# Dilated attention with a low-rank FFN on one core: the order of the fill is changed in five places

## The chip, the cores and the metric

The kernel runs on one core of a Trainium2 chip. The time is device microseconds of that core for one execution. A core has five engines that run their own instruction queues and meet at semaphores: TensorE (PE in the profile, its weight loads PEld), VectorE (DVE), ScalarE (ACT), GpSimd (POOL) and SyncE (SP), which here only issues DMAs. Times below are in us from the start of the span unless something else is said.

## The reference

The input is 8 batches of 512 rows of 128 numbers. Cut to what matters:

```python
def attn(h, w_q, w_k, w_v, w_o):          # 16 heads of 64, mask: own segment of 64, or a multiple of 4 away
    q, k, v = (h @ w).reshape(B, S, H, Dh) for w in (w_q, w_k, w_v)
    scores = einsum('bqhd,bkhd->bhqk', q, k) * Dh ** -0.5 + mask
    return einsum('bhqk,bkhd->bqhd', softmax(scores), v).reshape(B, S, H * Dh) @ w_o

def ffn(h, ...):
    return h @ W.T + b + h @ (up_aux @ (lora_up @ (lora_down @ down_aux))).T

x = x + layernorm(attn(layernorm(x)))
x = x + layernorm(ffn(layernorm(x)))
```

## The kernel before

The kernel never forms q, k and v. It folds the weights first: for each head, g is the product of the head's part of w_q and w_k, and vo that of w_v and w_o. Scores are then x g x', and the output is p x vo. w_q, w_k and w_v are turned by TensorE and *centred* (their first column is taken from the others), which needs one small copy and one subtraction per half (`centre`, L1167); w_o is centred on GpSimd into `wo_c` (L514). g is scaled by its largest entry, so that it fits a pair of f16 tiles, `g_hi` and `g_lo`: VectorE takes the maximum of the four banks of g over the columns (L1184), GpSimd takes the maximum over the partitions (`partition_all_reduce`, L512), VectorE makes the scale of it, ScalarE writes g_hi and VectorE g_lo. x, too, is kept as a sum of two f16 tiles (xT_hi and xT_lo, and by class xC_hi and xC_lo).

After that the work runs in 64 steps, one for each group of two heads of a batch, eight per batch. Each function `step(i, s)` of each engine issues what that engine does at place s: the y matmuls (y = g x, `project`, L545 to L547, one call for each of two heads), scores (`scores_begin`, `scores_middle`, `scores_end`), the row maximum on VectorE from a turned copy (L1060 to L1093), a shift by that maximum, which goes through a DMA and a second set of score matmuls (`shift_class`, `shift_local`), exp on ScalarE (L945), a split of p into p_hi (ScalarE) and p_lo (GpSimd, L450), attend matmuls (L599, L616), and the output matmuls with vo (L625). The stages lag by the constants `LAG_Y` to `LAG_TAIL`: a step's scores come one place after its y, its attend matmuls four places after it. All of it is written out by hand in program order for each engine, without a scheduler; an engine that waits holds up everything behind it on its queue.

The *fill* is what runs before all stages overlap: the loads, the folding of the weights, the first steps, and between them the small matmuls of the low-rank weight (LoRA, L778 to L800), each of which waits until a bank of `work` is free (`y_copied`). TensorE also runs transposes whose result nobody reads, 11 ahead of w_q's turning and 6 ahead of w_k's (`WARM_FIRST`, `WARM_SECOND`, L729, L736). SP issues x first, then w_q, w_k, w_v and w_o, then the small copies of the normalised x by class (L366), which wait for the first norm.

Of the kernel before, what the change touches and what calls it, by code (L numbers as in the profile page):

```python
# [25 lines left out]
ACT = mybir.ActivationFunctionType  # L26
ALU = mybir.AluOpType
# [4 lines left out]
DIL = 4  # L32
# [6 lines left out]
P = 128  # L39
HG = 2  # L40
GROUPS = HEADS // HG
PAIR = 2 * GROUPS

LAG_Y, LAG_S, LAG_SHIFT, LAG_PV = 5, 6, 7, 9
# [1 line left out]
LAST_LAG = LAG_TAIL + 6  # L47

WARM_FIRST, WARM_SECOND = 11, 6  # L50

G_LOAD, G_STATS, G_NORM, G_CLASS, G_XT, G_XV = 0, 0, 2, 3, 4, 5

# [44 lines left out]
def dilated_attention_lora_block(nc, x, w_q, w_k, w_v, w_o, ffn_w, ffn_b, lora_down, lora_up, down_aux, up_aux, out):  # L98
    B, S, D = x.shape
# [3 lines left out]
    NP = N_SEG // 2  # L103
    PAIRS_W = HEADS // 2
# [4 lines left out]
    TOTAL = B * GROUPS  # L109
# [3 lines left out]
    with ExitStack() as ctx:  # L113
# [10 lines left out]
        score = [psum(f"score{i}", [P, SC]) for i in range(2)]  # L124
        work = [psum(f"work{i}", [P, 512]) for i in range(2)]

        ident = sb("ident", [P, P])
# [9 lines left out]
        wo_sb = sb("wo_sb", [P, PAIRS_W, D])  # L138
        wqT = sb("wqT", [P, PAIRS_W, D])
        wkT = sb("wkT", [P, PAIRS_W, D])  # L140
        wvT = sb("wvT", [P, PAIRS_W, D])
        wo_c = sb("wo_c", [P, PAIRS_W, D])
# [4 lines left out]
        col0 = sb("col0", [P, 4, PAIRS_W])  # L147
# [12 lines left out]
        bias = sb("bias", [P, D])  # L160
# [3 lines left out]
        x_in = [sb(f"x_in{i}", [P, NP, D]) for i in range(2)]  # L164
        x_stats = sb("x_stats", [P, NP, 6])
        x_mv = sb("x_mv", [P, NP, 2])
        x_var = sb("x_var", [P, NP])
        x_rstd = sb("x_rstd", [P, NP])
        xn = sb("xn", [P, 8, D])
# [44 lines left out]
        wq_loaded, wk_loaded, wv_loaded, wo_loaded = (sem(f"{w}_loaded") for w in ("wq", "wk", "wv", "wo"))  # L214
# [3 lines left out]
        wq_turned, wk_turned, wv_turned = (sem(f"{w}_turned") for w in ("wq", "wk", "wv"))  # L218
        wq_col, wk_col, wv_col = (sem(f"{w}_col") for w in ("wq", "wk", "wv"))
        wq_ready, wk_ready, wv_ready = (sem(f"{w}_ready") for w in ("wq", "wk", "wv"))  # L220
        wo_ready = sem("wo_ready")
# [103 lines left out]
        def by_head(t):  # L325
            return t.rearrange("p (h d) -> p h d", d=D)
# [79 lines left out]
        def _(pool):  # L406
# [91 lines left out]
                    wait_batch(pool, f_ln_ready, p, 1, 1)  # L498
                    pool.tensor_tensor(x_out[:], f_ln[:], x_mid[:], ALU.add).then_inc(x_out_ready, 1)

            step(0, 0)

            pool.wait_ge(x_rstd_ready, 1)
            pool.wait_ge(xn_cleared, 1)
            for t in range(NP):
                last = pool.tensor_scalar(xn[:, DIL + t, 1:D], x_in[0][:, t, 1:D], x_mv[:, t, 0:1], x_rstd[:, t:t + 1], ALU.subtract, ALU.mult)
            last.then_inc(xn_ready, 1)
            for s in range(1, LAG_Y):
                step(0, s)

            pool.wait_ge(g_own_max, 1)
            pool.partition_all_reduce(g_max[:, 1:2], g_max[:, 0:1], P, RMAX).then_inc(g_all_max, 1)  # L512
            pool.wait_ge(wo_loaded, 16)
            pool.tensor_tensor(wo_c[:], wo_sb[:], wo_sb[:, :, 0:1].to_broadcast([P, PAIRS_W, D]), ALU.subtract).then_inc(wo_ready, 1)  # L514
            for s in range(LAG_Y, LAG_STEPS):
                step(0, s)
            steps(step)
# [18 lines left out]
        def _(pe):  # L536
# [99 lines left out]
            def step(i, s):  # L636
# [46 lines left out]
                if py.valid(TOTAL):  # L683
# [1 line left out]
                    if 0 < PAIR * i + s - LAG_Y < 5:  # L685
                        pe.wait_ge(lora_copied, PAIR * i + s - LAG_Y)
                    project(py, 1)
                if new:

                    wait_batch(pe, xT_lo_ready, p, 1, 1)  # L690
                if tail:
# [33 lines left out]
                        output(pv, h)  # L725

            for n in range(WARM_FIRST):
                pe.transpose(work[1][:, 0:P], ident[:], ident[:])  # L729
            pe.wait_ge(wq_loaded, 16)  # L730
            for c in range(PAIRS_W):
                last = pe.transpose(score[0][:, c * P:c * P + P], wq_sb[:, c * P:c * P + P], ident[:])
                if c % 4 == 3:
                    last.then_inc(wq_turned, 1)
            for n in range(WARM_SECOND):
                pe.transpose(work[1][:, 0:P], ident[:], ident[:])  # L736
            pe.wait_ge(wk_loaded, 16)
            for c in range(PAIRS_W):
                last = pe.transpose(score[1][:, c * P:c * P + P], wk_sb[:, c * P:c * P + P], ident[:])
# [46 lines left out]
            pe.wait_ge(vo_copied, 1)  # L786
            vo_matmuls(3)
            pe.wait_ge(y_copied, 2 * HG)
            pe.matmul(work[1][0:RANK, 0:D], ldT[:], da_sb[:], start=True, stop=True).then_inc(lora_done, 1)

            step(0, LAG_Y + 2)
            pe.wait_ge(y_copied, 3 * HG)
            pe.matmul(work[1][0:UDIM, 0:D], luT[:], lora_a[:], start=True, stop=True).then_inc(lora_done, 1)

            step(0, LAG_Y + 3)
            pe.wait_ge(y_copied, 4 * HG)
            pe.wait_ge(lora_copied, 3)
            pe.matmul(work[1][:, 0:D], lora_c[:], uaT[:], start=True, stop=False)
            pe.matmul(work[1][:, 0:D], w_sb[:], ident[:], start=False, stop=True)
# [64 lines left out]
        def _(act):  # L864
# [93 lines left out]
            act.dma_start(da_sb[:], down_aux).then_inc(f_loaded, 16)  # L958
            act.dma_start(ua_sb[:], up_aux).then_inc(f_loaded, 16)

            for s in range(LAG_Y):
                step(0, s)

# [54 lines left out]
        def _(dve):  # L1018
# [76 lines left out]
            def step(i, s):  # L1095
# [27 lines left out]
                if p.g == G_STATS and p.valid(TOTAL):  # L1123
# [2 lines left out]
                    wait_batch(dve, x_var_ready, p, 1, 0)  # L1126
                    wait_batch(dve, xn_ready, p, 1, 0)
                    norm_stats(NP, x_in[p.par], x_stats, x_mv, x_stat_step, x_stats_ready, p)
                if p.g == G_NORM and p.valid(TOTAL) and PAIR * i + s > G_NORM:

                    wait_batch(dve, x_rstd_ready, p, 1, 1)
                    wait_batch(dve, xv_ready, p, 1, 0)
                    wait_batch(dve, xT_done, p, 1, 0)
                    for t in range(NP):
                        last = dve.tensor_scalar(xn[:, DIL + t, 1:D], x_in[p.par][:, t, 1:D], x_mv[:, t, 0:1], x_rstd[:, t:t + 1],
                                                 ALU.subtract, ALU.mult)
                    last.then_inc(xn_ready, 1)
# [23 lines left out]
                if tail[6]:  # L1161
                    norm_apply(f_ln, ffn, 2, f_ln_ready, pt[6])

            for s in range(LAG_Y - 1):
                step(0, s)

            def centre(k, to, n, src, turned, col_sem, ready):  # L1167

                dve.wait_ge(turned, k + 1)
                col = col0[:, n, 4 * k:4 * k + 4]  # L1170
                bank = by_head(src[:, 512 * k:512 * k + 512])
                dve.tensor_copy(col, bank[:, :, 0]).then_inc(col_sem, 1)
                dve.wait_ge(col_sem, k + 1)
                dve.tensor_tensor(to[:, 4 * k:4 * k + 4, :], bank, col.unsqueeze(2).to_broadcast([P, 4, D]), ALU.subtract).then_inc(ready, 1)

            for k in range(2):
                centre(k, wqT, 0, score[0], wq_turned, wq_col, wq_ready)
            for k in range(2):
                centre(k, wkT, 1, score[1], wk_turned, wk_col, wk_ready)
            step(0, LAG_Y - 1)  # L1180

            for n, (_, bank) in enumerate(G_BANKS):
                dve.wait_ge(g_done, 8 * (n // 2 + 1))
                dve.tensor_reduce(g_max[:, 4 + n:5 + n], bank, AX_X, ALU.max, apply_absolute_value=True).then_inc(g_max_step, 1)  # L1184
            dve.wait_ge(g_max_step, 4)
            dve.tensor_reduce(g_max[:, 0:1], g_max[:, 4:8], AX_X, ALU.max).then_inc(g_own_max, 1)
            centre(0, wvT, 2, score[1], wv_turned, wv_col, wv_ready)
            dve.wait_ge(g_all_max, 1)
            dve.tensor_scalar(g_max[:, 1:2], g_max[:, 1:2], TINY, None, ALU.max).then_inc(g_max_step, 1)
            dve.wait_ge(g_max_step, 5)  # L1190
# [4 lines left out]
            for m, (k, (n0, n1)) in enumerate(((0, (0, 1)), (1, (0, 1)), (2, (0, 4)), (0, (1, 4)), (1, (1, 4)), (3, (0, 4)))):  # L1195
                first, bank = G_BANKS[k]
                dve.wait_ge(g_hi_ready, m + 1)
                dve.scalar_tensor_tensor(g_lo[:, first + n0:first + n1, :], by_head(bank[:, n0 * D:n1 * D]), g_scale, g_hi[:, first + n0:first + n1, :],  # L1198
                                         ALU.mult, ALU.subtract).then_inc(g_lo_ready, 1)
                if m == 1:  # L1200
                    centre(1, wvT, 2, score[1], wv_turned, wv_col, wv_ready)
                if m == 4:
                    step(0, LAG_Y)
# [114 lines left out]
```

## Time and profile before

| | us |
|---|---|
| median of 3 runs | 646.79 (646.58 to 646.85) |
| profiled execution | 647.44 |
| its span, first to last instruction | 645.7 |
| TensorE busy | 595.6 |
| VectorE busy | 538.5 |
| GpSimd busy | 494.2 |
| ScalarE busy | 487.9 |

The span is what the rows count; the profiled execution's own time is 1.7 us longer than it. Busy shares are means over fill, middle and tail, which have different limits, so the table says which engine is worked hardest, not which wait sets the end.
### The profile page before, as it was taken

The page shows a single profiled execution, that of the slowest core. Times are in us where ns is not written, and L with a number is a line of the kernel's source. Part 1 is how long each engine was busy: PE and PEld are TensorE (multiplying, and loading weights), DVE is VectorE, ACT ScalarE, POOL GpSimd, SP SyncE. Part 2 cuts the span into 40 slices and gives each one's busy share as a digit, 9 for nine tenths or more (in the row PEclk, how much of TensorE's full clock was granted, in tenths as well). Part 3 has the DMA queues.
Part 4 walks back from the last instruction along what each step waited for, and adds up shares of the span by engine and source line. Part 5 has one row for each costly group of instructions (what it writes and reads, how often), then busy time and mean ns, then how long its engine had stood idle before and what let it go on. Part 6 is the DMA issues. An engine that isn't in the chain of part 4 may idle for free.

```text
span 645.7 us, 21735 instructions
## 1 busy us (share of the span) xinstructions
PE 595.6 (92%) x8694; PEld 450.5 (70%) x8694; DVE 538.5 (83%) x1612; ACT 487.9 (76%) x815; POOL 494.2 (77%) x296
## 2 busy tenths in 40 slices
PE   6588999999999999999999999999999999999871
PEld 5345777776777767776777767776777767777761
DVE  4366877889889988989889988999889988989676
ACT  1446888887788877887788877887888887888840
POOL 5325679787889778887889778887889787888832
PEclk9588999999999999999999999999999999999995
DMA  5000000000001100100001100100001100000000
GB/s 171 1 2 18 14 7 2 19 19 19 3 3 35 35 2 3 35 19 20 2 2 36 35 2 3 36 19 19 2 3 35 29 9 3 18 20 2 20 18 16
DMA packets 16392, 12.15 MB, mean 19 GB/s; under 512 B 4287, under 2 KB 13988, under 8 KB 16292
## 3 DMA queue, kind: packets, MB, share of 16 engines
q1 hardware_dynamic: 15824, 10.62, 5.6%
q8 instruction: 68, 1.11, 0.7%
q14 instruction: 32, 0.26, 0.1%
q10 hardware_dynamic: 468, 0.15, 0.1%
HBM read 6.44 MB, written 2.10 MB: 13 GB/s over the span
## 4 chain that ended last, share of the span: by engine, by line
PE 71%; DVE 11%; issue 8%; ACT 6%; POOL 2%; DMA 0%; ACTq 0%; DVEq 0%; POOLq 0%
PE work L625 16%; PE score L552 12%; PE work L599 10%; PE score L559 8%; PE work L616 7%; PE work L545 4%; PE score L569 4%; PE work L547 4%; PE work L546 3%; DVE blk_max L1065 2%; DVE turned L1060 2%; ACT y_sb L912 2%; DVE att L1052 1%; ACT p_hi L924 1%; PE work L679 1%
## 5 line engine op out<-in xcount | busy, mean ns | idle before, releaser
L450 POOL TENSOR_TENSOR p_lo<-p,p_hi 128x1536 f16<-128x1536 f32 x63 | 195.7, 3106 | 2.8 <-ACT p_hi L882 2.7
L464 POOL TENSOR_TENSOR y_lo<-y_sb,y_hi 128x1024 f16<-128x1024 f32 x64 | 136.6, 2134 | 71.9 <-ACT y_hi L922 71.9
L1060 DVE STREAM_TRANSPOSE turned<-score 128x1536 f32<-128x1536 f32 x64 | 112.9, 1765 | 22.9 <-PE score L559 22.9
L625 PE MATMUL work<-vo,z_sb 128*128 128x128 f32 x992 | 127.1, 281 | 2.8 <-ACT z_sb L940 2.8
L912 ACT ACTIVATE y_sb<-work 128x512 f32<-128x512 f32 x128 | 76.3, 596 | 69.7 <-PE work L547 66.9
L625 PEld LDWEIGHTS work<-vo,z_sb 128*128 128x128 f32 x992 | 115.4, 191 | 8.9 <-ACT z_sb L940 4.0
L1065 DVE TENSOR_REDUCE blk_max<-turned 128x48 f32<-128x1536 f32 x64 | 112.2, 1753 | 2.2
L945 ACT ACTIVATE p<-score,g_max 128x1536 f32<-128x1536 f32 x63 | 97.1, 1541 | 0.0
L874 ACT ACTIVATE u_sb<-work,rden 128x128 f32<-128x128 f32 x216 | 61.6, 368 | 33.8 <-DVE rden L1048 33.8
L444 POOL TENSOR_TENSOR att_odd<-att_odd,u_sb 128x512 f32<-128x512 f32 x54 | 72.8, 1348 | 8.2 <-ACT u_sb L874 8.2
L922 ACT ACTIVATE y_hi<-y_sb 128x1024 f16<-128x1024 f32 x64 | 67.7, 1057 | 2.0
L1052 DVE SCALAR_TENSOR_TENSOR att<-work,rden,att 128x128 f32<-128x128 f32 x216 | 64.2, 339 | 1.9
L940 ACT ACTIVATE z_sb<-work 128x512 f32<-128x512 f32 x122 | 65.1, 583 | 0.2 <-PE work L599 0.2
L924 ACT ACTIVATE p_hi<-p 128x1024 f16<-128x1024 f32 x62 | 64.6, 1041 | 0.0
L1073 DVE TENSOR_REDUCE quad_max<-blk_max 32x48 f32<-32x48 f32 x256 | 49.1, 192 | 8.1
L545 PE MATMUL work<-xC_hi,g_hi 128*128 128x512 f16 x128 | 50.3, 393 | 2.9 <-DVE g_lo L1198 2.9
L599 PE MATMUL work<-p_hi,xv_hi 128*128 128x128 f16 x504 | 49.3, 220 | 2.7 <-DVE att L1052 1.0
L547 PE MATMUL work<-xC_lo,g_hi 128*128 128x512 f16 x128 | 49.8, 389 | 0.0
L546 PE MATMUL work<-xC_hi,g_lo 128*128 128x512 f16 x128 | 49.7, 388 | 0.0
L599 PEld LDWEIGHTS work<-p_hi,xv_hi 128*128 128x128 f16 x504 | 32.5, 98 | 23.3 <-issue 9.0
L599 PE MATMUL work<-p_hi,xv_lo 128*128 128x128 f16 x504 | 48.7, 219 | 0.0
L599 PE MATMUL work<-p_lo,xv_hi 128*128 128x128 f16 x504 | 48.7, 219 | 0.0
(194 smaller groups left out, 1145.8 us busy)
## 6 DMA issues: line engine op xcount, KB each, us to landing
x_in<-_attn_hidden_states_dram SPq DMA_DIRECT2D x8, 256.0 KB, 3.1
xn<-xn SPq DMA_DIRECT2D x32, 64.0 KB, 2.2
x_res<-_attn_hidden_states_dram SPq DMA_DIRECT2D x8, 256.0 KB, 2.9
out_dram<-x_out SPq DMA_DIRECT2D x7, 256.0 KB, 2.5
y_lo<-shift SPq DMA_DIRECT2D x64, 2.0 KB, 1.7
wq_sb<-in_L_attn_w_q_dram SPq DMA_DIRECT2D x1, 512.0 KB, 4.1
wk_sb<-in_L_attn_w_k_dram SPq DMA_DIRECT2D x1, 512.0 KB, 6.2
wv_sb<-in_L_attn_w_v_dram SPq DMA_DIRECT2D x1, 512.0 KB, 7.2
```

The source lines that it names most:

```text
L444: pool.tensor_tensor(att_odd[p.par][:], att_odd[p.par][:], u_sb[p.s % 2][:], ALU.add).then_inc(added_odd, 1)
L450: pool.tensor_tensor(p_lo[p.s % 4][:], p32[p.s % 2][:], p_hi[p.s % 4][:], ALU.subtract).then_inc(p_ready, 1)
L464: pool.tensor_tensor(y_lo[p.s % 4][:].rearrange("d h g r i -> d (h g r i)"), y_sb[p.s % 2][:].rearrange("d h n -> d (h n)"), y_hi[p.s % 4] ...
L545: pe.matmul(work[h][:], g_hi[:, head, :], xh, start=True, stop=False)
L547: pe.matmul(work[h][:], g_hi[:, head, :], xl, start=False, stop=True).then_inc(y_done, 1)
L552: pe.matmul(half[:, :, r % 2, :], xC[p.par][:, r, :], y[p.s % 4][:, :, :, r, :].rearrange("d h g i -> d (h g) i"), start=False, stop=end a ...
L599: last = pe.matmul(z[h][:, r, :].rearrange("d (g i) -> d g i", i=SI), xv[p.par][:, r, :], pr[p.s % 4][:, col:col + 2 * P].rearrange("k (g ...
L625: last = pe.matmul(to[h][:, r * P:(r + 1) * P], z_sb[p.s % 2][h][:, r * P:(r + 1) * P], vo[:, h * PAIRS_W + p.g, :], start=True, stop=True)
L912: act.activation(y_sb[py.s % 2][:, h, :], work[h][:], ACT.Copy).then_inc(y_copied, 1)
L945: act.activation(p32[pm.s % 2][:], score[pm.s % 2][:], ACT.Exp, scale=exp_scale).then_inc(exp_ready, 1)
L1060: dve.transpose(turned[:], score[p.s % 2][:]).then_inc(turned_ready, 1)
L1065: dve.tensor_reduce(blk_max[:], turned[:].rearrange("q (b k) -> q b k", k=32), AX_X, ALU.max).then_inc(blk_max_ready, 1)
```

## The change

Five things are changed, all in the fill. GpSimd makes wo_c before the maximum over partitions, not after it. ScalarE subtracts w_q's first column (one activation with a bias for each 128 columns), and VectorE only copies that column, negated. The first norm of x, on GpSimd until now, is done by VectorE with the line that does the later ones. xT_lo is made behind the maxima of g on VectorE, and TensorE no longer waits for it there; both halves of w_v are centred behind the second g_lo. TensorE runs 6, 8 and 12 transposes without a reader ahead of three LoRA matmuls.

```diff
-WARM_FIRST, WARM_SECOND = 11, 6
+WARM_FIRST, WARM_SECOND, WARM_FILL = 11, 6, (6, 8, 12)
...
-            step(0, 0)
-
-            pool.wait_ge(x_rstd_ready, 1)
-            pool.wait_ge(xn_cleared, 1)
-            for t in range(NP):
-                last = pool.tensor_scalar(xn[:, DIL + t, 1:D], x_in[0][:, t, 1:D], x_mv[:, t, 0:1], x_rstd[:, t:t + 1], ALU.subtract, ALU.mult)
-            last.then_inc(xn_ready, 1)
-            for s in range(1, LAG_Y):
+            for s in range(LAG_Y):
                 step(0, s)
 
+            pool.wait_ge(wo_loaded, 16)
+            pool.tensor_tensor(wo_c[:], wo_sb[:], wo_sb[:, :, 0:1].to_broadcast([P, PAIRS_W, D]), ALU.subtract).then_inc(wo_ready, 1)
             pool.wait_ge(g_own_max, 1)
             pool.partition_all_reduce(g_max[:, 1:2], g_max[:, 0:1], P, RMAX).then_inc(g_all_max, 1)
-            pool.wait_ge(wo_loaded, 16)
-            pool.tensor_tensor(wo_c[:], wo_sb[:], wo_sb[:, :, 0:1].to_broadcast([P, PAIRS_W, D]), ALU.subtract).then_inc(wo_ready, 1)
...
-                if new:
+                if new and py.valid(TOTAL):
 
                     wait_batch(pe, xT_lo_ready, p, 1, 1)
...
+            def idle(n):
+
+                for _ in range(n):
+                    pe.transpose(work[1][:, 0:P], ident[:], ident[:])
...
             pe.wait_ge(y_copied, 2 * HG)
+            idle(WARM_FILL[0])
             pe.matmul(work[1][0:RANK, 0:D], ldT[:], da_sb[:], start=True, stop=True).then_inc(lora_done, 1)
...
+            for k in range(2):
+                act.wait_ge(wq_col, k + 1)
+                for c in range(4 * k, 4 * k + 4):
+                    last = act.activation(wqT[:, c, :], score[0][:, c * P:c * P + P], ACT.Identity, bias=col0[:, 0, c:c + 1])
+                last.then_inc(wq_ready, 1)
...
-                if p.g == G_NORM and p.valid(TOTAL) and PAIR * i + s > G_NORM:
+                if p.g == G_NORM and p.valid(TOTAL):
+                    if PAIR * i + s == G_NORM:
+                        dve.wait_ge(xn_cleared, 1)
...
+            step(0, 0)
+            for k in range(2):
+                dve.wait_ge(wq_turned, k + 1)
+                dve.tensor_scalar(col0[:, 0, 4 * k:4 * k + 4], by_head(score[0][:, 512 * k:512 * k + 512])[:, :, 0], -1.0, None, ALU.mult).then_inc(wq_col, 1)
+            for s in range(1, LAG_Y - 1):
                 step(0, s)
...
             for k in range(2):
-                centre(k, wqT, 0, score[0], wq_turned, wq_col, wq_ready)
-            for k in range(2):
                 centre(k, wkT, 1, score[1], wk_turned, wk_col, wk_ready)
-            step(0, LAG_Y - 1)
-
...
-            centre(0, wvT, 2, score[1], wv_turned, wv_col, wv_ready)
+            step(0, LAG_Y - 1)
             dve.wait_ge(g_all_max, 1)
...
                 if m == 1:
+                    centre(0, wvT, 2, score[1], wv_turned, wv_col, wv_ready)
                     centre(1, wvT, 2, score[1], wv_turned, wv_col, wv_ready)
```

The other two calls of `idle`, with 8 and 12, stand in the same way behind the waits for `y_copied` of the next two places.

On GpSimd, around the maximum over partitions (g_max; the bare ISA rows are the changes of loaded code), the difference reads:

```order
 L438 TENSOR_TENSOR x_rstd<-x_var,neg_half 128x4
-L506 TENSOR_SCALAR xn<-x_in,x_mv,x_rstd 128x127 x4
-L512 ISA
-L512 ISA g_max<-g_max 128x1
-L514 ISA
-L514 TENSOR_TENSOR wo_c<-wo_sb 128x1024
+L505 TENSOR_TENSOR wo_c<-wo_sb 128x1024
+L507 ISA
+L507 ISA g_max<-g_max 128x1
+L464 ISA
 L464 TENSOR_TENSOR y_lo<-y_sb,y_hi 128x1024
```

The norm is gone, wo_c stands ahead of the first of the two ISA rows around the maximum, and the second one now stands ahead of the first y_lo.

On VectorE, from the second half of w_k (wkT; col is its first column) to the scale of g (made in g_max), before:

```order
L1174 TENSOR_TENSOR wkT<-score,col 128x512
L1100 TENSOR_TENSOR xT_lo<-work,xT_hi 128x512
L1184 TENSOR_REDUCE g_max<-score 128x1 x4
L1186 TENSOR_REDUCE g_max<-g_max 128x1
L1172 COPY col<-score 128x4
L1174 TENSOR_TENSOR wvT<-score,col 128x512
L1189 TENSOR_SCALAR g_max<-g_max 128x1
```

And the same place after the change, down to the first of the two halves of w_v:

```order
L1184 TENSOR_TENSOR wkT<-score,col 128x512
L1190 TENSOR_REDUCE g_max<-score 128x1 x4
L1192 TENSOR_REDUCE g_max<-g_max 128x1
L1104 TENSOR_TENSOR xT_lo<-work,xT_hi 128x512
L1195 TENSOR_SCALAR g_max<-g_max 128x1
L1197 RECIPROCAL g_max<-g_max 128x1
L1198 TENSOR_SCALAR g_max<-g_max 128x1
L1204 SCALAR_TENSOR_TENSOR g_lo<-score,g_max,g_hi 128x128 x2
L1182 COPY col<-score 128x4
L1184 TENSOR_TENSOR wvT<-score,col 128x512
```

The maxima follow wkT directly, xT_lo has gone behind them, and w_v's first half has gone from between the maxima and the scale to behind the first two g_lo; its second half follows with the same two rows.

## Rows read from the trace of the kernel before

**Rows 1.** The page, part 2: busy tenths and TensorE clock in 40 slices.

```profile
PE   6588999999999999999999999999999999999871
...
PEclk9588999999999999999999999999999999999995
```

**Rows 2.** Chain of waits, 0 to 66 us: start, us, what.

```profile
16.95 7.60 issue
24.55 1.89 POOL wo_c L514
...
26.58 3.75 PE score L766 x16
...
35.84 0.33 PE work L545
...
42.05 0.32 PE work L545
...
50.38 0.32 PE work L545
...
59.34 0.53 PE work L545
...
60.30 0.67 PE work L599 x12
```

**Rows 3.** Timeline of GpSimd: start, us, instruction, [idle before <-releaser].

```profile
2.61 0.28 POOL L413 TENSOR_SCALAR_AFFINE_SELECT ident<-ident 128x128 f32<-128x128 f32 x1 [0.31 <-issue]
...
7.05 3.27 POOL L506 TENSOR_SCALAR xn<-x_in,x_mv,x_rstd 128x127 f32<-128x127 f32 x4
16.49 0.38 POOL L512 PARTITION_ALL_REDUCE g_max<-g_max  x1 [6.17 <-DVE g_max L1186]
...
55.02 3.09 POOL L450 TENSOR_TENSOR p_lo<-p,p_hi 128x1536 f16<-128x1536 f32 x1
```

**Rows 4.** w_o's load: SyncE's timeline, then DMA issues with us to landing.

```profile
2.86 0.48 SPq L390 DMA_DIRECT2D wo_sb<-in_L_attn_w_o_dram  x1
...
wo_sb<-in_L_attn_w_o_dram SPq DMA_DIRECT2D x1, 512.0 KB, 8.2
```

**Rows 5.** Timeline of TensorE, 0 to 62 us.

```profile
2.95 2.61 PE L729 MATMUL work<-ident 128*128 128x128 f32 x11 [2.95 <-POOL ident L413]
...
8.55 1.04 PE L739 MATMUL score<-ident,wk_sb 128*128 128x128 f32 x8
...
14.43 1.10 PE L757 MATMUL score<-ident,wv_sb 128*128 128x128 f32 x8
18.47 0.38 PE L545 MATMUL work<-xC_hi,g_hi 128*128 128x512 f16 x1 [2.94 <-DVE g_lo L1198]
...
20.29 0.63 PE L547 MATMUL work<-xC_lo,g_hi 128*128 128x512 f16 x1
...
30.80 1.06 PE L569 MATMUL score<-mask,ident_b 128*128 128x512 bf16 x2
...
39.35 0.60 PE L569 MATMUL score<-mask,ident_b 128*128 128x512 bf16 x2 [0.46 <-ACT vo L977]
...
46.01 1.01 PE L569 MATMUL score<-mask,ident_b 128*128 128x512 bf16 x2 [1.43 <-ACT p L945]
...
55.29 0.60 PE L569 MATMUL score<-mask,ident_b 128*128 128x512 bf16 x2 [2.12 <-ACT p L945]
```

**Rows 6.** Timeline of VectorE, 0 to 80 us.

```profile
9.38 0.69 DVE L1174 TENSOR_TENSOR wkT<-score,col 128x512 f32<-128x512 f32 x1
...
11.70 0.69 DVE L1100 TENSOR_TENSOR xT_lo<-work,xT_hi 128x512 f16<-128x512 f32 x1 [0.83 <-ACT xT_hi L898]
13.68 2.48 DVE L1184 TENSOR_REDUCE g_max<-score 128x1 f32<-128x512 f32 x4 [1.29 <-PE score L752]
...
75.69 2.05 DVE L1135 TENSOR_SCALAR xn<-x_in,x_mv,x_rstd 128x127 f32<-128x127 f32 x4
```

**Rows 7.** TensorE by 1-us windows: length, busy (count), granted clock, DMA.

```profile
35.00:36.00 1.00, 1.00 (x17) 0.58 0.00 0
```

More of the change, by code:

```diff
@@ L725, in step @@
                         output(pv, h)
-            for n in range(WARM_FIRST):
-                pe.transpose(work[1][:, 0:P], ident[:], ident[:])
+            def idle(n):
+                for _ in range(n):
+                    pe.transpose(work[1][:, 0:P], ident[:], ident[:])
+            idle(WARM_FIRST)
             pe.wait_ge(wq_loaded, 16)
@@ L734, in _ @@
                     last.then_inc(wq_turned, 1)
-            for n in range(WARM_SECOND):
-                pe.transpose(work[1][:, 0:P], ident[:], ident[:])
+            idle(WARM_SECOND)
             pe.wait_ge(wk_loaded, 16)
@@ L792, in _ @@
             pe.wait_ge(y_copied, 3 * HG)
+            idle(WARM_FILL[1])
             pe.matmul(work[1][0:UDIM, 0:D], luT[:], lora_a[:], start=True, stop=True).then_inc(lora_done, 1)
@@ L796, in _ @@
             pe.wait_ge(y_copied, 4 * HG)
+            idle(WARM_FILL[2])
             pe.wait_ge(lora_copied, 3)
@@ L1162, in step @@
                     norm_apply(f_ln, ffn, 2, f_ln_ready, pt[6])
-            for s in range(LAG_Y - 1):
+            step(0, 0)
[3 more added lines that the diff above has]
+            for s in range(1, LAG_Y - 1):
                 step(0, s)
```

## The prediction

> **What bounds the kernel now.** I read the page first [rows 1]: in its line of slices TensorE is full from the fourth slice to the last few, at the full clock from the fifth on. So the middle is TensorE's own work, step after step, and the change touches none of it. A gain can only come from the fill, the first 60 us, and it counts once: whatever reaches the first attend matmuls earlier moves everything behind it by as much. So the second view is the chain of waits in order of time [rows 2]. The piece to see is 16.95 to 24.55: 7.60 us in which GpSimd runs nothing that the profile shows, between the all-reduce and wo_c. TensorE's vo matmuls wait for wo_c and start at 26.58. 
>
> **The change, part by part.**
>
> *wo_c ahead of the maximum.* The way back from the all-reduce then lies ahead of y_lo, which the program needs only much later. But wo_c waits for its weights: issued at 2.86, landed 8.2 us later, at 11.06 [rows 4]. It takes 1.89 [rows 2], so GpSimd, which has nothing else left ahead of it, reaches the ISA row at 12.95 instead of 10.32, the end of the norm [rows 3]. What that swap costs the trace bounds from both sides. Above: 6.17, the idle time ahead of the all-reduce. Below: nothing, since the ISA row in front of the first affine_select sits in an idle stretch of 0.31 [rows 3]; that one, I take it, finds its code in place. The nearest row in kind is the way back, a real swap, 7.60 [rows 2]. It is above the upper bound, so I take the upper bound, 6.17. The all-reduce then starts at 12.95 + 6.17 = 19.12, or 2.63 *later* than now.
>
> In a sentence of its own: the Trainium skill's page GPSIMD Engine Reference (§2.1 Instruction dispatch) says that the first call to freshly loaded code pays about 6 us, 5.95 as measured there, with no instruction in the profile; by it the all-reduce would start at 18.90 and my time below would be 0.22 lower. No row here shows that figure itself.
>
> *The early edits.* ScalarE centring w_q, VectorE doing the first norm (2.05 for four, on VectorE's row of a later batch, against 3.27 on GpSimd [rows 6, 3]) and xT_lo behind the maxima let the g matmuls start sooner: they wait for wkT's first half (ended at 10.07 now, some 0.5 later behind the norm on VectorE, by my estimate) instead of for xT_lo (ended at 12.39 [rows 6]), which is about 1.8. VectorE's four maxima end at 16.16 now (13.68 + 2.48 [rows 6]), the all-reduce starts 0.33 later; an all-reduce released by them alone would so start near 14.66. With the swap ending at 19.12 these 1.8 us are slack: I cost the three edits at nothing, and 14.66 is the end of the range for a swap that costs nothing. xT_lo and ScalarE's xC_lo fall into the same slack.
>
> *From the all-reduce to vo.* Now the first y matmul starts 1.98 after the all-reduce (18.47 against 16.49 [rows 3, 5]); then 19.12 + 1.98 = 21.10. Six matmuls of 512 columns follow. TensorE has been idle since 13.7 (now since 15.53, the end of the wv row) and I take 1.2 GHz for them, 0.43 each for 512 columns (the one at 20.29 shows 0.63 with its tail [rows 5]): 2.58, to 23.68. vo also needs wvT. Both halves are now centred behind the second g_lo, one more centring (0.8) than stands there now; that ends about 0.9 ahead of 23.68 and is hidden. If it were not, it would cost what it exceeds. wo_c is ready since 12.95. So vo starts at 23.68 instead of 26.58: **-2.90**. y_lo now stands right behind the way back and starts as long after the all-reduce as wo_c does now (24.55 - 16.49 = 8.06), near 27.2. It takes some 2 us, and its readers, the shifts, come after the second scores (39.35 now [rows 5]): nobody waits.
>
> *Clock over vo and the first scores.* Now it returns at 35.84 (0.58 over 35 to 36 [rows 7]), 9.26 after vo began. I take the same distance, so nothing is gained. The ends: were vo and all up to there run at 2.4 GHz, half of 9.26, 4.6, would go; were it to return at 35.84 as now, half of 2.9, 1.45, would be lost.
>
> *Idle transposes.* Eight transposes took 1.04 at the full clock [rows 5], 0.13 each. Six ahead of the first LoRA matmul cost 0.78, against a wait of 0.46 for vo's copy at 39.35 that they fill [rows 5]: **+0.3**. Eight (1.04) go into the 1.43 us ahead of 46.01, twelve (1.56) into the 2.12 ahead of 55.29 [rows 5], both waits for ScalarE's exp: nothing, since that cover is larger. What they are to give is the clock. The second scores run from 39.35 to 42.05 at the full clock, 2.70. The third run 46.01 to 50.38, 4.37, and the fourth 55.29 to 59.34, 4.05 [rows 2, 5], both at 1.2 GHz in part, both behind these waits. With the waits filled to about three quarters I take 2.70 for each: **-1.67 and -1.35**. What is late next is ScalarE: its y_hi, p_hi and exp follow the same matmuls and move with them. GpSimd's p_lo for the first attend ends at 58.11 now [rows 3], 4.27 earlier then, 53.84; TensorE wants it at 60.30 - 5.62 = 54.68 [rows 2]. Hidden by 0.8.
>
> Here a rule of the Trainium skill speaks against the change. The row first: at the start TensorE runs transposes alone, eleven in 2.61 (0.24 each) from 2.95, and at 8.55 eight take 1.04 [rows 5], so they brought the full clock by themselves. The page TensorE: Matmul & The Clock Gate (Part 4, PE-mode transpose) says that the full clock does not engage for transposes, which do not count as work in the same way. By it the two drops would stay, and the sum would lose its 3.02 us; that is the second rival, and the row disagrees with the rule.
>
> **Sum:** -2.90 + 0.3 - 1.67 - 1.35 = -5.62. The profiled run took 647.44 (span 645.7), 0.65 above the median of 646.79; the same step from the median gives **641.2**.
>
> **The rivals.** *The swap is short.* For: the row only bounds it. Against: its counterpart is 7.60. With the all-reduce at 14.66 the chain gains 4.46 more, 636.7; and since TensorE would then idle only 2.9 ahead of y, the clock may hold and give up to 4.6 more, 632.1. *The transposes don't hold the clock,* so one edit doesn't do what it says: drops as now, 641.2 + 3.0 = 644.2. *The clock does not come back in the fill.* Place: from vo at 23.68 to the first attend. For: TensorE idles over 7 us before it, in one piece, and what comes first, vo and small transposes, did not bring the clock back for 9.26 us before. Then the three later scores take what the first one took at 1.2 GHz (30.80 to 35.84, 5.0) instead of 2.70, 4.37 and 4.05: +2.3, +0.7, +1.0. The y matmuls between them add about 0.5 each, four times, 2.0; vo's second half and six transposes at 0.24 ahead of the second scores 2.8; eight (1.9) and twelve (2.9) overrun their waits by 0.5 and about 2.0. Together 11.3, less 2.9: 655. It decides from the point where it holds for half of that stretch, some 5.6 us of loss. Against: in the first 8.5 us [rows 5] and at 35.84 [rows 7] the clock came back within one stretch of work without gaps, and the stretch from 21.1 on has none to 35.
>
> **How the numbers follow.** Forecast (swap as long as its bound, clock as said) 0.65, between 636.6 (clock back sooner) and 642.6 (as late as 35.84). Short swap 0.13, 632.1 to 636.7. Transposes of no use 0.12, 644.2. Clock not back 0.10, of which 0.04 ends within 0.2% (1.3 us, about what a measurement of this kernel can tell from no change) and 0.06 beyond it. The range from 635.0 to 644.5 holds the forecast, the third case and a part of the short swap, some 0.8. Faster 0.90, same 0.04, slower 0.06.
>
> **What would show it.** In the profile after: wo_c at 11.1; the all-reduce at 19.1, with GpSimd idle for some 6 us ahead of it that VectorE's maximum, done near 14.4, no longer explains; y_lo at 27.2; the first y at 21.1 and vo at 23.7; the clock back near 33 and not lower again before the tail; scores beginning near 36.8, 43.4 and 51.0; the first attend near 54.7. An all-reduce near 14.7 makes the forecast too high by 4.5 or more; drops near 43 and 50 make it too low by up to 3.0.

## The result, and the profile after

| | us |
|---|---|
| changed kernel, median of 14 runs | 643.08 (639.45 to 644.25) |
| kernel before, 14 runs on the same chip | 646.58 (643.24 to 648.44) |
| ratio | 0.9949, 95% interval 0.9932 to 0.9966 |
| profiled execution, its span | 642.58, 640.8 |

The change makes the kernel 0.5% faster, 3.5 us between the medians. The forecast was a gain of 5.6. The two profiled executions differ by more than the medians, 647.44 - 642.58 = 4.86, because before's was 0.86 above its median of these runs and after's 0.50 below its own. Executions of one kernel spread over some 5 us here, so a profile pair tells *where* time goes, and only medians tell *how much*.

The page after, slices and one queue (that of the instruction fetches, which was "68, 1.11, 0.7%" before). The dip at slices 3 and 4 of [rows 1] is gone from the busy tenths and from the clock:

```profile
PE   7799999999999999999999999999999999999771
...
PEclk9599999999999999999999999999999999999995
...
q8 instruction: 69, 1.13, 0.7%
```

GpSimd's timeline after, to be held against [rows 3]; in brackets the idle time before the row and what ended it:

```profile
10.69 1.90 POOL L505 TENSOR_TENSOR wo_c<-wo_sb 128x1024 f32<-128x1024 f32 x1 [3.76 <-DMA wo_sb<-in_L_attn_w_o_dram]
18.36 0.38 POOL L507 PARTITION_ALL_REDUCE g_max<-g_max  x1 [5.78 <-issue]
25.64 2.12 POOL L464 TENSOR_TENSOR y_lo<-y_sb,y_hi 128x1024 f16<-128x1024 f32 x1 [6.90 <-issue]
```

VectorE's timeline after; the first row is its own maximum, the second its wait for GpSimd:

```profile
15.60 0.16 DVE L1192 TENSOR_REDUCE g_max<-g_max 128x1 f32<-128x4 f32 x1
18.77 0.15 DVE L1195 TENSOR_SCALAR g_max<-g_max 128x1 f32<-128x1 f32 x1 [2.41 <-POOL g_max L507]
```

VectorE's maximum ends at 15.76, the all-reduce starts at 18.36, and 5.78 us of idle time in front of it are now put down to "issue". That is the swap of code into the all-reduce, which [rows 3] could only bound by 6.17. The Trainium skill (GPSIMD Engine Reference, §2.1 Instruction dispatch) gives about 6 us, 5.95 as measured there, for the first call to freshly loaded code; the rows here agree nearly, 5.63 to 5.78 in the six runs where nothing else released it.

TensorE's timeline after, against [rows 5]:

```profile
20.18 0.58 PE L538 MATMUL work<-xC_hi,g_hi 128*128 128x512 f16 x1 [5.25 <-DVE g_lo L1204]
22.82 3.78 PE L762 MATMUL score<-wo_c,wvT 64*128 64x128 f32 x16
...
35.90 0.60 PE L562 MATMUL score<-mask,ident_b 128*128 128x512 bf16 x2
...
40.44 1.09 PE L724 MATMUL work<-ident 128*128 128x128 f32 x8
...
42.56 0.60 PE L562 MATMUL score<-mask,ident_b 128*128 128x512 bf16 x2 [0.68 <-ACT p L944]
...
46.88 1.53 PE L724 MATMUL work<-ident 128*128 128x128 f32 x12
...
50.16 0.60 PE L562 MATMUL score<-mask,ident_b 128*128 128x512 bf16 x2 [0.51 <-ACT p L944]
```

And the chain of waits after, against [rows 2]:

```profile
45.25 0.32 PE work L538
...
52.85 0.32 PE work L538
...
53.61 0.67 PE work L592 x12
```

Step by step, before and after: vo starts at 26.58 and 22.82, **-3.76**. From vo to the second scores it is 12.77 and 13.08, **+0.31** (six transposes). From the second to the third scores it is 6.66 in both; from the third to the fourth 9.28 and 7.60, **-1.68**; from the fourth to the first attend 5.01 and 3.45, **-1.56**. Sum -6.69. The clock, by windows of 4 us (length, busy, granted clock), holds at 2.4 GHz through both places where it fell before:

```profile
28.00:32.00 4.00, 4.00 (x28) 0.50 0.00 0
32.00:36.00 4.00, 4.00 (x32) 0.99 0.00 0
...
40.00:44.00 4.00, 3.32 (x29) 1.00 0.02 6
...
48.00:52.00 4.00, 3.49 (x22) 1.00 0.00 0
```

So the fill gains 6.7, yet the span is only 645.7 - 640.8 = 4.9 shorter. I followed the turned scores on VectorE (L1064, one row a step) through both traces: the gain is 6.7 through the middle, falls by 0.26 at one step (the same step in every kernel with the early edits, and in neither e_wo_only nor e_idle_only below), and stays 6.44 to the last of these rows; the span keeps 4.9. The other 1.5 are lost in one place behind them, in the tail. The chain there, after:

```profile
595.61 0.21 DVE shift L1097
595.84 3.16 DMA y_lo<-shift
599.04 0.61 PE score L545 x4
```

and before, the same place:

```profile
602.04 0.21 DVE shift L1093
602.27 1.64 DMA y_lo<-shift
603.95 0.61 PE score L552 x4
```

This is the last but one of the 64 shifts; the one behind it is not on the chain, so "the last shift" below means this one, the last on the chain. Its DMA, 2 KB in 48 packets, lands after 3.16 us instead of 1.64. The DMA view of 5 us around it, after (40 slices of 0.125 us):

```profile
GB/s 0 0 0 0 0 0 0 0 0 0 0 134 12 1 0 0 0 0 0 1 0 0 0 0 0 0 0 0 0 0 0 0 0 0 0 0 0 0 0 0
...
q8 instruction: 1, 0.02, 1.2%
```

and before:

```profile
GB/s 0 0 0 0 0 0 0 0 0 0 0 11 6 0 0 0 0 0 131 0 0 0 0 0 0 0 0 0 0 0 0 0 0 0 0 0 0 0 0 0
```

The spike of 131 or 134 is one packet of an instruction fetch, 16 KB; it took 0.93 us on its DMA engine. Before, it comes 0.84 us *after* the shift's packets; after, in the same slice as they do, and the last three of them (slice 19) start some 0.8 us behind the others, at 597.90 to 597.93, just where the fetch's packet ends (596.99 + 0.93 = 597.92). That accounts for 0.8 of the 1.5; what makes the rest is not shown. The queue moved 1.11 MB for 8694 matmul rows on TensorE before, that is 17388 instructions with their weight loads, about 256 for each of its 68 packets. The change adds 26 transposes, 52 instructions, so the fetches fall at other places of the program. That it is TensorE's queue I infer from these counts; no row names the engine.

The meeting is no rarity. Counted from the DMA packets of the fourteen traces of this document, 83 of their 896 shifts have a packet of this queue start within the 1.3 us before or the 0.2 us behind their own first packet: they land after 1.90 us or more, 2.32 in the median, and the other 813 after 1.66 in the median (2.64 at most). Four of the 83 are in the trace of before, none of them the last shift. What the change did was to bring a fetch to a shift that is on the chain.

### The profile page after: what moved, and what is told of

It reads as the page before. It is cut to its first block, busy times and chain, and to the rows that moved or that the text cites. A ratio compares the mean times of both kernels' runs of the same rounds, so it can differ in the third digit from the quotient of the medians.

```text
span 640.8 us, 21792 instructions
## 1 busy us (share of the span) xinstructions
PE 597.0 (93%) x8720; PEld 453.2 (71%) x8720; DVE 538.6 (84%) x1614; ACT 490.6 (77%) x823; POOL 491.3 (77%) x292
## 3 DMA queue, kind: packets, MB, share of 16 engines
HBM read 6.44 MB, written 2.10 MB: 13 GB/s over the span
## 4 chain that ended last, share of the span: by engine, by line
PE 71%; DVE 13%; issue 8%; ACT 6%; DMA 1%; POOL 1%; SPq 0%; ACTq 0%; DVEq 0%; POOLq 0%
PE work L618 15%; PE score L545 11%; PE work L592 10%; PE score L552 8%; PE work L609 7%; PE work L538 4%; PE work L540 4%; PE score L562 4%; PE work L539 4%; DVE blk_max L1069 2%; DVE turned L1064 2%; ACT y_sb L911 1%; DVE att L1056 1%; ACT p_hi L923 1%; PE work L672 1%
## 5 line engine op out<-in xcount | busy, mean ns | idle before, releaser
L1064 DVE STREAM_TRANSPOSE turned<-score 128x1536 f32<-128x1536 f32 x64 | 113.0, 1765 | 14.4 <-PE score L552 14.4
```

The lines of the kernel that those rows point to most:

```text
L1064: dve.transpose(turned[:], score[p.s % 2][:]).then_inc(turned_ready, 1)
```

## The experiments

Theory going in: the swap into the all-reduce, pushed back by wo_c's load, sets vo; the transposes hold the clock; and the loss in the tail is the fetch that the 26 transposes have moved. Rivals: the tail's loss comes from the new order of the engines, not from the count; the clock comes and goes whatever is run in the gaps; the early edits carry the gain. Below, "fill" is the shift of the turned scores in the middle against the profile of before, "end" that of the span. Ratios are to runs of the kernel before taken beside each group, with medians of 646.56 (a1 to e_wo_act), 644.68 (e_idle14 to e_warm_vo, on another chip) and 645.53 (from e_early on), so kernels are compared by ratio and not by time. All kernels compute the full output.

**a1** is the changed kernel once more, without an edit.

> The changed kernel once more, timed against the kernel before on this chip. Theory (the tail collision is fixed by instruction numbers): its profile again shows the last shift's DMA (the one issued ahead of the end) landing after about 3.2 us with one of TensorE's instruction fetches at the same moment, and the time is again some 3.5 us below before. Rival (the collision was a chance of that one execution): the last shift lands after 1.6 to 2.0 us. In both, the all-reduce starts 5.8 us after wo_c ends, near 18.4, since the code swap sets it and not VectorE's maximum.

643.11 (12 runs), ratio 0.9947 [0.9922, 0.9972]: the same. In its profile wo_c starts at 11.43 (its load landed later), the all-reduce at 19.07 behind 5.75 of idle time; the fill gains 5.99, the end 3.59, and the last shift lands after 3.73. So the loss in the tail is there again, and wo_sb's landing, by which wo_c's start moved by 0.74 between two executions, is now on the path.

**e_noidle**: the changed kernel without the transposes.

```diff
-WARM_FIRST, WARM_SECOND, WARM_FILL = 11, 6, (6, 8, 12)
+WARM_FIRST, WARM_SECOND, WARM_FILL = 11, 6, (0, 0, 0)
```

> The changed kernel without its three runs of transposes in the fill (0 instead of 6, 8 and 12). Theory (they hold the clock): the second scores begin about 0.3 us earlier, but the clock drops ahead of the third and of the fourth scores, each then takes 4.0 to 4.4 us instead of 2.7, and the first attend comes 2.7 us later than in the changed kernel: 645.8 against 643.1. Rival (the transposes do nothing, TensorE's other work holds the clock): third and fourth scores take 2.7 each, 642.8.

641.82 (12 runs), 0.9933 [0.9903, 0.9963]: not slower than the whole change, rather faster, so the expectation missed. In its profile the clock does fall at both places, by the same windows:

```profile
40.00:44.00 4.00, 2.56 (x20) 0.81 0.02 6
...
52.00:56.00 4.00, 4.00 (x30) 0.59 0.01 1
```

and the fill gains only 3.5; but the last shift lands in 1.65 and the end keeps 3.3. Five of its 12 executions took 637.8 to 639.4, the other seven 641.4 to 644.8. The profiled one (644.17) is of the seven. Only it has a profile, but the mean granted clock of every execution is on record: 0.979 to 0.981 in the five, 0.969 to 0.974 in the seven. So the clock was lower for longer in the seven; where, only the profiled one shows.

**e_wo_only**: the kernel before, with wo_c moved and nothing else.

```diff
-            pool.wait_ge(g_own_max, 1)
-            pool.partition_all_reduce(g_max[:, 1:2], g_max[:, 0:1], P, RMAX).then_inc(g_all_max, 1)
             pool.wait_ge(wo_loaded, 16)
             pool.tensor_tensor(wo_c[:], wo_sb[:], wo_sb[:, :, 0:1].to_broadcast([P, PAIRS_W, D]), ALU.subtract).then_inc(wo_ready, 1)
+            pool.wait_ge(g_own_max, 1)
+            pool.partition_all_reduce(g_max[:, 1:2], g_max[:, 0:1], P, RMAX).then_inc(g_all_max, 1)
```

> The kernel before with one part of the change alone: wo_c ahead of the maximum over partitions. Theory (the swap sets the all-reduce): wo_c near 10.7, all-reduce near 18.4 although VectorE's maximum is done at 16.4, vo near 22.9, 3.7 us earlier than before; the clock drops of the fill stay; 643 against 646.6. Rival (the early edits on ScalarE and VectorE carry the gain): the all-reduce comes 1.9 us later than before, nothing else moves, and the time is 646 to 648.

641.16 (12 runs), 0.9914 [0.9885, 0.9943]. GpSimd's timeline:

```profile
10.84 1.89 POOL L512 TENSOR_TENSOR wo_c<-wo_sb 128x1024 f32<-128x1024 f32 x1 [0.49 <-DMA wo_sb<-in_L_attn_w_o_dram]
18.39 0.38 POOL L514 PARTITION_ALL_REDUCE g_max<-g_max  x1 [5.65 <-issue]
```

The all-reduce starts where it starts in the whole change, though VectorE's maximum ends 0.6 later (16.39): with wo_c first, the early edits buy nothing. vo starts at 22.86, against 22.82. e_noidle, which has the early edits besides, is no faster (0.9933). One move of two statements gives all of the change's gain.

**e_wo_act**: the changed kernel with wo_c taken off GpSimd; VectorE makes the negated column ahead of its maxima, ScalarE the subtraction.

```diff
-            pool.wait_ge(wo_loaded, 16)
-            pool.tensor_tensor(wo_c[:], wo_sb[:], wo_sb[:, :, 0:1].to_broadcast([P, PAIRS_W, D]), ALU.subtract).then_inc(wo_ready, 1)
...
+                if PAIR * i + s == G_XT:
+                    act.wait_ge(wo_col, 1)
+                    for c in range(PAIRS_W):
+                        last = act.activation(wo_c[:, c, :], wo_sb[:, c, :], ACT.Identity, bias=col0[:, 3, c:c + 1])
+                    last.then_inc(wo_ready, 1)
...
+            dve.wait_ge(wo_loaded, 16)
+            dve.tensor_scalar(col0[:, 3, :], wo_sb[:, :, 0], -1.0, None, ALU.mult).then_inc(wo_col, 1)
```

> The changed kernel with wo_c on ScalarE (eight activations with a bias, between xC_hi and xC_lo; VectorE makes the negated first column ahead of the maxima), so that GpSimd has nothing between the first norm's rstd at 6.9 and the all-reduce. Theory (the swap begins when GpSimd reaches it, and takes 5.8): swap over near 12.8, so VectorE's maximum releases the all-reduce near 15.9, 2.4 us earlier than in the changed kernel, vo near 20.4; 640.7, and down to 636 if the clock holds over the shorter idle. Rival (the all-reduce's start is bound to something else, as a load of its code at its first call): the all-reduce stays near 18.4 or comes 5.8 after the maximum, near 21.5; 643 to 646.

635.64 (6 runs), 0.9852 [0.9818, 0.9885]. GpSimd's row and two of TensorE's:

```profile
13.92 0.38 POOL L506 PARTITION_ALL_REDUCE g_max<-g_max  x1 [6.67 <-DVE g_max L1198]
```

```profile
15.92 0.38 PE L537 MATMUL work<-xC_hi,g_hi 128*128 128x512 f16 x1 [3.09 <-DVE g_lo L1210]
...
17.68 2.05 PE L761 MATMUL score<-wo_c,wvT 64*128 64x128 f32 x16 [0.30 <-DVE wvT L1188]
```

Now the swap runs while VectorE is still busy, and the all-reduce waits for its maximum alone. vo starts 5.1 earlier than in the changed kernel and takes 2.05 instead of 3.78, since the clock holds at 2.4 GHz here. The gap ahead of y is shorter (3.09 against 5.25), but that is not shown to be the reason: the kernel before loses the clock behind a gap of 2.94 [rows 5]. The fill gains 15.8, but the last shift lands after 3.42 and the end gains 13.0: the same 26 transposes, the same late landing, in quite another order of the fill.

**e_idle14**: the changed kernel with 14 transposes instead of 26, a count that leaves the fetch behind the shift.

```diff
-WARM_FIRST, WARM_SECOND, WARM_FILL = 11, 6, (6, 8, 12)
+WARM_FIRST, WARM_SECOND, WARM_FILL = 11, 6, (0, 6, 8)
```

> The changed kernel with 0, 6 and 8 transposes in the fill instead of 6, 8 and 12, so that TensorE has 24 instructions fewer (a transpose counts two, with its weight load). Theory (TensorE's instruction fetches come at fixed counts of its instructions, and one of them meets the last shift's DMA): the fetch falls some 0.4 us behind that DMA instead of on it, the shift lands after 1.6 to 2.0 us instead of 3.2 and more, the clock still holds in the fill, and what the fill gained reaches the end: 640.5 against 643.1. Rival (the late landing has another cause, or the twelve and six transposes are all needed for the clock): 643 to 645.

638.63 (6 runs), 0.9884 [0.9851, 0.9917]. The fetch comes 0.35 us behind the shift's first packet, the shift lands in 1.64, and of 7.96 gained in the fill 7.65 are left at the end. So the loss in the tail is gone. The medians differ by more than that loss, 0.9884 against 0.9949, some 4 us; 1.3 of it is in this profile's fill, where the clock is back 6.5 us after vo began (23.11 to 29.6) and not 9.3 as in the changed kernel, and the rest has no row.

**e_wo_act14** and **e_wo_act0**: e_wo_act with (0, 6, 8) and with (0, 0, 0) transposes.

> The kernel with wo_c on ScalarE, and 0, 6 and 8 transposes. Theory: the fill gains some 15 us as with 6, 8 and 12 (first attend near 44.5), and the last shift no longer meets the fetch, which gives back 2.5 us: 633. Rival (the late landing has another cause): 635.6, as with 6, 8 and 12.

> The kernel with wo_c on ScalarE and no transposes in the fill. Theory: the clock drops ahead of the third and fourth scores, 3 us lost in the fill, and no late landing of the last shift: 636. Rival (with no long idle ahead of vo the clock holds by itself): 632.7.

635.58 (6 runs), 0.9839 [0.9803, 0.9874], and 632.70 (6 runs), 0.9800 [0.9768, 0.9832]. In both the shift lands in 1.63, and of the fill's 14.8 and 13.85 nearly all reaches the end, 14.6 and 13.6. But e_wo_act14's median did not follow: I had expected 633, and it is the rival's 635.6, with a ratio that the intervals do not separate from e_wo_act's 0.9852. Its runs lie in two groups, 632.9 to 634.3 with a mean clock of 0.983 or 0.984 and 636.8 to 638.2 with 0.978 or 0.979. The earlier landing is thus shown in the profile, and its worth is not shown in these six runs. For e_wo_act0 I had expected falls of the clock, as before, and 636; its profile has none after 24 us, with the gaps left open, and the time is the rival's 632.7.

**e_warm_vo**: no transposes in the fill's three places, 26 of them behind w_v's turning, to hold the clock for y and vo, and at the same time the same count at another place.

```diff
-WARM_FIRST, WARM_SECOND, WARM_FILL = 11, 6, (6, 8, 12)
+WARM_FIRST, WARM_SECOND, WARM_FILL = 11, 6, (0, 0, 0)
...
                     last.then_inc(wv_turned, 1)
+            idle(26)
```

> The changed kernel without its 26 transposes in the fill, but with 26 behind w_v's turning, where TensorE waits more than 5 us for the all-reduce and the scale. Same number of instructions for TensorE as in the changed kernel. Theory: the clock holds over the y matmuls, vo and the first scores, some 4 us gained there, and may drop ahead of the third and fourth scores, 3 us lost; the last shift meets the fetch and lands after 3 us or more, as in the changed kernel and unlike the one without transposes (1.6 to 2.0): about 642. Rival for the landing (it hangs on the place of the transposes, not on their count): 1.6 to 2.0 us and 640.

642.08 (12 runs), 0.9953 [0.9923, 0.9984]. The last shift lands after 3.59: it is the count that decides, not the place. The transposes end at 16.1, TensorE then waits 5.29 us for g all the same, and y and vo still run at 1.2 GHz: the gain expected there did not come, so that the time came out near the 642 expected is luck. And the clock holds over the third and fourth scores although their waits stand open (timeline of TensorE, then the windows):

```profile
43.10 0.61 PE L562 MATMUL score<-mask,ident_b 128*128 128x512 bf16 x2 [1.44 <-ACT p L945]
50.70 0.61 PE L562 MATMUL score<-mask,ident_b 128*128 128x512 bf16 x2 [1.97 <-ACT p L945]
```

```profile
40.00:44.00 4.00, 2.20 (x21) 1.00 0.02 6
...
48.00:52.00 4.00, 2.03 (x12) 1.00 0.00 0
```

**e_early**: the early edits alone, that is, the changed kernel with wo_c back behind the all-reduce and no transposes.

```diff
-WARM_FIRST, WARM_SECOND, WARM_FILL = 11, 6, (6, 8, 12)
+WARM_FIRST, WARM_SECOND, WARM_FILL = 11, 6, (0, 0, 0)
...
-            pool.wait_ge(wo_loaded, 16)
-            pool.tensor_tensor(wo_c[:], wo_sb[:], wo_sb[:, :, 0:1].to_broadcast([P, PAIRS_W, D]), ALU.subtract).then_inc(wo_ready, 1)
             pool.wait_ge(g_own_max, 1)
             pool.partition_all_reduce(g_max[:, 1:2], g_max[:, 0:1], P, RMAX).then_inc(g_all_max, 1)
+            pool.wait_ge(wo_loaded, 16)
+            pool.tensor_tensor(wo_c[:], wo_sb[:], wo_sb[:, :, 0:1].to_broadcast([P, PAIRS_W, D]), ALU.subtract).then_inc(wo_ready, 1)
```

> The early edits alone: the changed kernel with wo_c back behind the maximum over partitions and without its 26 transposes. Theory (with no weights' wait ahead of it the code swap hides behind VectorE's maximum): the maximum and with it the all-reduce come 1.2 to 2.5 us earlier than in the kernel before, wo_c again some 8 us behind, vo earlier by as much, the last shift lands after 1.6 to 2.0: 644 to 645.5. Rival (the early edits give nothing, as next to wo_c ahead of the maximum): 646.5.

644.40 (12 runs), 0.9980 [0.9955, 1.0005], a gain that the interval does not separate from none. GpSimd's timeline:

```profile
14.01 0.38 POOL L505 PARTITION_ALL_REDUCE g_max<-g_max  x1 [6.83 <-DVE g_max L1192]
21.28 1.88 POOL L507 TENSOR_TENSOR wo_c<-wo_sb 128x1024 f32<-128x1024 f32 x1 [6.88 <-issue]
```

The all-reduce moves from 16.49 to 14.01, but the way back keeps wo_c until 21.28 and vo until 23.31. In the profile the fill gains 3.7, about as much as wo_c's move alone (3.8). In these two profiles the two parts of the change are two ways to the same gain: behind the swap, wo_c is late; in front of it, wo_c's load makes the swap late. The medians do not say so: 0.9980 against 0.9914, with intervals that do not meet. The profiled execution of wo_c's move alone (643.64) is one of its slowest; the mean clock of its twelve goes up to 0.984, that of e_early's up to 0.978. Why that is so stays open.

**e_idle_only**: the kernel before with the 26 transposes and nothing else.

```diff
+WARM_FIRST, WARM_SECOND, WARM_FILL = 11, 6, (6, 8, 12)
...
             pe.wait_ge(y_copied, 2 * HG)
+            for _ in range(WARM_FILL[0]):
+                pe.transpose(work[1][:, 0:P], ident[:], ident[:])
```

The other two loops stand at the other two places.

> The kernel before with the 26 transposes in the fill alone. Theory: the fill gains up to 2.7 us where the clock would have dropped ahead of the third and fourth scores, and the last shift, on which a fetch of TensorE's instructions now falls, lands 1.5 to 2.5 us later: 645.5 to 646.5, no gain that can be measured. Rival (the late landing needs the other edits): 644.

646.20 (12 runs), 1.0012 [0.9991, 1.0034]: no gain. In the profile the fill gains 3.97 and the end 2.3, with the shift on the chain:

```profile
598.32 3.27 DMA y_lo<-shift
```

The runs lie at 645.2 to 647.8, those of before beside them at 643.5 to 648.7. Their mean clocks lie at 0.972 to 0.980, those of before at 0.967 to 0.979, and 7 of the 23 are below 0.972. That fits a gain in those executions that would lose the clock and a loss of some 1.6 in all of them.

**b1** and **b2**: e_wo_act0 again, and with 14 transposes behind w_v's turning, to shorten the gap ahead of y.

```diff
                     last.then_inc(wv_turned, 1)
+            idle(14)
```

> The best so far once more (wo_c on ScalarE, no transposes in the fill): 632.7 again if it holds on another chip, all-reduce released by VectorE's maximum between 14 and 15.5, no late landing.

> The same with 14 transposes behind w_v's turning, where TensorE waits some 3 us for the scale. Theory (gaps in TensorE's work make the clock drop): the clock holds over the y matmuls and vo, up to 1.7 us less: 631.5. Rival (the clock holds or drops there by chance of the execution): 632.7, as without them. The fetch falls some 0.4 us behind the last shift, which lands after 1.6 to 2.0.

633.70 (6 runs), 0.9849 [0.9802, 0.9897], and 631.88 (5 runs), 0.9798 [0.9769, 0.9828]. b1's profile caught an execution of 640.5 with the clock at 1.2 GHz from y on and falls at both later places, so e_wo_act0 loses the clock in some executions. b2's runs lie closest together of all, 631.2 to 633.4. In its profile y and vo run at the full clock (vo at 18.04, in 2.05), and the shift lands in 1.63; but the clock falls at the fourth scores (0.64 in the mean from 40 to 44 us). It is the best version I found, 2.0% below the kernel before, though the interval does not separate it from e_wo_act0 (0.9800) or b1.

## Why the prediction was right, and where it was wrong

**The swap, right.** GpSimd's idle time named "issue", in front of the all-reduce and no longer explained by VectorE, shows it as foretold, and the short-swap rival falls with it. I took the upper bound, 6.17; it was 5.78, 0.39 less. That the bound lay so close was luck: in the kernel before VectorE's maximum happened to end just behind the hidden swap. wo_c could start 0.37 earlier than wo_sb's row of before said (10.69 against 11.06), and the y matmuls began 1.82 after the all-reduce, not 1.98. Together with the six of y that makes vo 22.82 instead of 23.68 and the term -3.76 instead of -2.90: right in mechanism, too small by 0.86.

**The early edits at nothing, right.** e_wo_only shows it: without them the all-reduce starts at 18.39, with them at 18.36. The reason given, slack behind the swap, holds too: e_wo_act, where the swap is hidden, turns the same edits into an all-reduce at 13.92. One reading in it missed: VectorE's maximum, foretold near 14.4, ended at 15.76, because TensorE waited for w_q's load in this execution and began to turn w_q at 6.30, not at 5.52 as before. In a1, the same kernel again, it ended at 14.32. Either way it ends ahead of the swap and moves nothing.

**The clock over vo and the first scores, right.** It was back 9.3 after vo began, as before. That the distance is the same is in part luck: e_idle14 runs the same instructions up to there and had the clock back after 6.5.

**The idle transposes, right in the profile and wrong in the medians.** The terms +0.3, -1.67 and -1.35 measured +0.31, -1.68 and -1.36 (the fourth scores up to the next y, 4.05 and 2.69); the other 0.20 of the -1.56 above are the y matmuls behind them, which the sum had left out. By the Trainium skill (TensorE: Matmul & The Clock Gate, Part 4, PE-mode transpose) the falls should have stayed; in the profile after they are gone. But e_warm_vo and e_wo_act0 kept the clock over the same gaps without them, and e_noidle lost it, so one execution can't credit the transposes with it. All profiles together say more: in the six with transposes in these gaps (after, a1, e_wo_act, e_idle14, e_wo_act14, e_idle_only) the clock falls at neither place, and in the eight without it falls at both in five (before, e_noidle, e_wo_only, e_early, b1) and at one in b2. So the transposes seem to keep it, which a profile per kernel suggests and does not prove. Their net over many executions, the loss in the tail included, is nothing that can be measured (e_idle_only, 1.0012).

**"Whatever reaches the first attend matmuls earlier moves everything behind it by as much", and "the change touches none of" the middle: this step failed.** Of 6.69 us at the first attend, 4.9 reached the end. The transposes were costed by their time on TensorE alone. That they also shift where the instruction fetches fall was no term of the sum. The last shift landed after 3.2 to 3.7 us with 26 added transposes (the changed kernel, a1, e_wo_act, e_warm_vo, e_idle_only), and after 1.63 to 1.65 with none or 14 (e_noidle, e_wo_only, e_idle14, e_wo_act14, e_wo_act0, e_early, b1, b2), whatever the order of the fill. That settles the count against the order. The forecast of 641.2 was 1.9 too low by the median, although the fill gained 1.07 more than its sum: 1.8 of it was lost behind the fill. The sum also took the two falls of the clock in one profile for those of every execution, and before's own executions spread from 643.24 to 648.44.

**Left open:** why the clock, over gaps without transposes, falls in some executions and not in others. Each kernel has one profiled execution, and none of the runs separates it.

## What to carry to other kernels

When an engine pays a fixed swap of code, ask what stands in front of the swap as well as behind it: something that waits for a load there delays the swap itself, and it is best on another engine altogether. Filler instructions are not free outside the place they fill: they move every later instruction fetch, and a small DMA on the critical path may meet one; try a few counts. And where executions of one kernel differ by as much as the change is worth, take the mechanism from profiles and the size from medians.

## What I had not expected of the hardware

A single instruction fetch of 16 KB, 0.93 us on one DMA engine in the changed kernel, made a 2 KB DMA of 48 packets that started in the same instant land 1.5 to 2.1 us later (3.16 to 3.73 against 1.64). The way out of the all-reduce's code costs more than the way in: 6.8 to 7.7 us of "issue" behind it (6.81 in e_idle_only, 6.90 after, 7.67 in e_wo_act), against 5.6 to 5.8 in front. And the early part of the program varies between executions: wo_c, where it waits for wo_sb's load, starts between 10.69 and 12.07.
